# Attention output written head by head in 128 query columns, and turned back by one transposition

**Profiler page.** One profiled execution on the slowest core, in us unless ns is written; L12 is line 12 of the kernel. 1 busy time (PEld: TensorE's weight loads), 2 busy tenths in 40 slices (PEclk: granted clock), 3 DMA queues, 4 the chain that ended last, 5 costly groups with the idle time before them and its releaser, 6 DMA issues. The chain is left out here.

```text
span 852.8 us, 19213 instructions
## 1 busy us (share of the span) xinstructions
PE 759.7 (89%) x7487; PEld 543.7 (64%) x7487; DVE 518.9 (61%) x1622; ACT 450.8 (53%) x923; POOL 356.3 (42%) x318
## 2 busy tenths in 40 slices
PE   6999999999999999999999998628999888989983
PEld 3556666566666566666666665415988777878872
DVE  7887888988988988987887887611212112212210
ACT  5576586585585686676676673202434334424420
POOL 3000000032322322322322334563877877877877
PEclk9999999999999999999999998559999999999996
DMA  4941000001001000000000111113454555654533
GB/s 131 384 178 52 18 9 14 8 23 31 27 25 30 28 24 30 28 25 27 29 23 24 33 35 37 47 49 122 37 109 65 102 86 62 109 84 61 84 32 34
DMA packets 49124, 50.30 MB, mean 59 GB/s; under 512 B 5905, under 2 KB 39336, under 8 KB 48016
## 3 DMA queue, kind: packets, MB, share of 16 engines
q0 software_dynamic: 22528, 17.22, 14.2%
q1 hardware_dynamic: 26512, 31.93, 11.7%
HBM read 17.70 MB, written 31.59 MB: 58 GB/s over the span
## 5 line engine op out<-in xcount | busy, mean ns | idle before, releaser
L434 POOL DMA_INDIRECT out<-y_sb,xg x128 | 198.8, 1553 | 67.7 <-issue 53.5
L355 POOL DMA_INDIRECT slots_dram<-rows_sb,slot_id x128 | 125.9, 984 | 226.2 <-PE sT_ps L1122 189.0
L510 ACT ACTIVATE probsT<-sT_ps 128x1024 f32<-128x1024 f32 x128 | 132.2, 1033 | 59.9 <-PE sT_ps L1122 58.3
L677 DVE TRANSPOSE_TENSOR_REDUCE kmax<-sT_ps 128x32 f32<-128x1024 f32 x128 | 159.4, 1245 | 2.3 <-PE sT_ps L1105 1.9
L609 ACT ACTIVATE hT<-sT_ps 128x512 f32<-128x512 f32 x128 | 76.5, 598 | 151.5 <-PE sT_ps L1334 143.2
L1105 PE MATMUL sT_ps<-qbd,kT 64*128 64x256 f32 x1024 | 133.3, 380 | 0.0
L1042 DVE TENSOR_TENSOR y_sb<-o_ps,xg 128x256 f32<-128x256 f32 x32 | 13.6, 425 | 184.6 <-DMA out<-y_sb,xg 103.4
L1334 PE MATMUL sT_ps<-xT_hl,w_hl 128*128 128x512 f32 x384 | 101.4, 415 | 25.0 <-DVE xT_hl L1032 18.1
L372 POOL TENSOR_TENSOR xbias<-x_sb,bias_sb 128x256 f32<-128x256 f32 x32 | 23.3, 729 | 197.7 <-PE sT_ps L1122 197.7
L1105 PEld LDWEIGHTS sT_ps<-qbd,kT 64*128 64x128 f32 x1024 | 98.6, 191 | 9.8
L1334 PEld LDWEIGHTS sT_ps<-xT_hl,w_hl 128*128 128x128 f32 x384 | 73.1, 197 | 43.3 <-DVE xT_hl L1032 18.9
(11 more groups left out here) (169 smaller groups left out, 1112.9 us busy)
## 6 DMA issues: line engine op xcount, KB each, us to landing
slots_dram<-empty_rows SPq DMA_DIRECT2D x8, 1096.0 KB, 16.4
xg<-slots_dram SPq DMA_DIRECT2D x32, 274.0 KB, 4.4
out<-xbias SPq DMA_DIRECT2D x32, 128.0 KB, 1.8
w_sb<-in_L_ffn_w SPq DMA_DIRECT2D x16, 256.0 KB, 3.3
slots_dram<-rows_sb,slot_id POOLq DMA_INDIRECT x128, 2.4
out<-y_sb,xg POOLq DMA_INDIRECT x128, 3.3
out<-empty_rows SPq DMA_DIRECT2D x1, 1024.0 KB, 24.7
x_sb<-in_L_attn_x SPq DMA_DIRECT2D x1, 896.0 KB, 5.5
```

Source lines behind the costliest of these rows:

```text
L355: pool.indirect_dma_start(out=slots_dram, out_offset=bass.IndirectOffsetOnAxis(ap=slot_id[:, g % 2, k, j:j + 1].bitcast(U32), axis=0), in_ ...
L434: pool.indirect_dma_start(out=out, out_offset=bass.IndirectOffsetOnAxis(ap=xg[:, r, 4 * c + k, ROW - 1:ROW].bitcast(U32), axis=0), in_=y_s ...
L510: nc.scalar.activation(probsT[:, gp].rearrange("p b k h q -> p (b k h q)"), sT_ps[:, gp].rearrange("p b c -> p (b c)"), ACT.Exp).then_inc( ...
L677: nc.vector.tensor_reduce(kmax[:, u % 2, :], sT_ps[:, u % 2].rearrange("p b (c q) -> p (b c) q", q=32), AX.X, ALU.max, apply_transpose=Tru ...
```

**Timings so far.**

| | us |
|---|---|
| median of 3 runs | 856.26 |
| lowest, highest | 853.44, 856.49 |
| the profiled execution's own time | 854.53 |
| its span in the trace | 852.8 |
| PE (TensorE matmul) busy over the span | 759.7 (89%) |
| DVE (VectorE) busy | 518.9 (61%) |
| ACT (ScalarE) busy | 450.8 (53%) |
| POOL (GpSimd) busy | 356.3 (42%) |

**Computes.**

```python
def attn(x, Wq, Wk, Wv, Wo):          # x: 8 sequences x 1024 tokens x 128; 16 heads of width 8
    q, k, v = split_heads(x @ Wq), split_heads(x @ Wk), split_heads(x @ Wv)
    # each query sees itself and the 63 keys before it (window of 64)
    scores = einsum('bhld,bhlwd->bhlw', q, k_win) * 8 ** -0.5     # -inf before the start
    ctx = einsum('bhlw,bhlwd->bhld', softmax(scores), v_win)
    return ctx @ Wo

x = x + attn(layernorm(x), Wq, Wk, Wv, Wo)
# mixture of 8 experts, top 2 of a router's softmax, capacity 2048 rows each, 128 -> 512 -> 128 with gelu
x = x + moe(layernorm(x), w_router, w1, w2, bias)
```

**Patch.** The output columns of `weighted` in `u_ps` are ordered by half of the heads, head of the pair, block and query, where before they were ordered by block, half, head of the pair and query. After `weighted_T` a head's 128 queries are then the 128 partitions. `normalise` divides with two instructions over all 128 partitions and 64 elements each, and writes a dense [128, 128] tile; before it was two instructions over 64 partitions and 128 elements each, into a [128, 2, 128] tile whose other half stayed zero. `context_T` is one transposition, in place of two matmuls with a folding matrix (the sum of the identity's two halves). The rows of Wo are loaded in the order of the new columns, and the setting up of `ctx_sb` and `fold` goes.

```diff
-        ctx_sb = sb("ctx_sb", [P, 2, 2, HP * DH])
-        fold = sb("fold", [P, BLK])
+        ctx_sb = sb("ctx_sb", [P, 2, 2, 4, DH])
...
-                    at = two * HP + 4 * (j // 2 % 2) + 2 * (j // 4) + j % 2
+                    at = HP * (j // 2 % 2) + 4 * two + 2 * (j // 4) + j % 2
...
                 nc.vector.reciprocal(rden[:, :], o[:, :, 2 * DH]).then_inc(d_rden, 1)
                 dve.wait_ge(d_rden, g + 1)
-                for par in range(2):
-                    q = slice(par * BLK, (par + 1) * BLK)
-                    last = nc.vector.tensor_tensor(out=ctx_sb[q, :, par, :].rearrange("p b (j d) -> p b j d", d=DH),
-                                                   in0=o[q, :, par * DH:(par + 1) * DH].rearrange("p (b j) d -> p b j d", b=2),
-                                                   in1=rden[q, :].rearrange("p (b j) -> p b j", b=2).unsqueeze(3).to_broadcast([BLK, 2, HP, DH]),
-                                                   op=ALU.mult)
+                for h in range(2):
+                    heads = o_ps[:, :].rearrange("p (u h j c) -> p u h j c", u=2, h=2, c=STRIP)[:, :, h, :, h * DH:(h + 1) * DH]
+                    over = rden[:, :].rearrange("p (u h j) -> p u h j", u=2, h=2)[:, :, h, :].unsqueeze(3).to_broadcast([P, 2, 4, DH])
+                    last = nc.vector.tensor_tensor(out=ctx_sb[:, :, h, :, :], in0=heads, in1=over, op=ALU.mult)
...
-            nc.vector.memset(ctx_sb[:, :, :, :], 0.0)
-            nc.vector.tensor_tensor(out=fold[:, :], in0=ident[:, 0:BLK], in1=ident[:, BLK:P], op=ALU.add)
...
-                        last = mm(u_ps[STRIP * c:STRIP * (c + 1), (2 * blk + gp) * P:(2 * blk + gp + 1) * P],
+                        sums = u_ps[STRIP * c:STRIP * (c + 1), :].rearrange("p (u h b q) -> p u h b q", u=2, h=2, b=2)
+                        last = mm(sums[:, gp, :, blk, :],
...
             def context_T(g):
                 pe.wait_ge(s_ctx, g + 1)
-                for blk in range(2):
-                    last = mm(tail_ps[:, blk * BLK:(blk + 1) * BLK], ctx_sb[:, blk, :, :].rearrange("p h c -> p (h c)"),
-                              fold[:, :], start=True, stop=True)
-                last.then_inc(s_ctxT, 1)
+                nc.tensor.transpose(tail_ps[:, 0:P], ctx_sb[:, :, :, :, :].rearrange("p u h j d -> p (u h j d)"),
+                                    ident[:, :]).then_inc(s_ctxT, 1)
```

**Effect.** The kernel now needs 2.0% less time.

| | before | after |
|---|---|---|
| median of 8 runs each, us | 855.36 | 838.33 |
| lowest, highest | 853.44, 856.85 | 835.3, 840.7 |
| the profiled execution's own time | 854.53 | 837.97 |
| its span in the trace | 852.8 | 836.2 |
| PE busy over the span | 759.7 | 742.7 |

The ratio of the times is 0.9800, with a 95% interval of 0.9779 to 0.9822: 17.0 us less. In the kernel after, the division is on L704, `context_T` on L1141, `weighted_T` on L1136, and the subtraction `shifted` on L1118.

What follows compares the result with a forecast made beforehand. It took TensorE's order to set the pace in attention, with VectorE waiting in turn; between savings of 24 us (TensorE's whole) and 9 us (VectorE alone) it estimated 0.23 us per tile, 15 us, so 841 us, range 832 to 852.

Steps and rivals of the forecast that it cites:

- TensorE saves 0.37 us per tile: Right ahead of `shifted`: one transposition (0.29 us) replaces two folding products (0.66 us), 0.37 us less in each of 64 tiles.
- VectorE saves 0.14 us per tile: Right ahead of `shifts`: two divisions of 289 ns become two of about 218 ns, 0.14 us less per tile.
- TensorE's order sets the pace: In attention TensorE, busy 96.46 of 100 us, sets the pace; its whole saving, if gained, would be 24 us.
- the two wait for each other in turn: In attention, TensorE's saving counts only as far as VectorE (busy 83.81 of 100 us) can follow.
- 0.23 us per tile: Estimated net saving in each of 64 attention tiles, 15 us in all, between 9 us (VectorE alone) and 24 us (TensorE's whole).
- The new reads in runs of 8 elements and the split output could cost more: Reading `o_ps`, writing `weighted`: 0.1 us more per VectorE instruction, nothing gained on TensorE, 13 us more, 869 us; slower: chance 0.04.
- Start and experts stay as they are: Outside attention, the kernel's start and its experts part were expected to keep their times.

**Why the prediction came out as it did.**

The change took 17.0 us off, 855.36 to 838.33 us, and 15 us, to 841 us, had been forecast, with a range of 832 to 852. **The main cause of the measured outcome: the change shortens both engines' work in the same part of each tile by about the same amount, 0.33 us on TensorE and 0.35 us on VectorE, and the two bind in turn: in that part of a tile now one and now the other is the last to be ready.** The matmul that waits for both is the subtraction of the maxima (`shifted`): it comes right behind the turning (`context_T`) on TensorE, and needs `moving`, which VectorE makes behind the division. With the one transposition alone and the divisions in their old shape the time fell by 0.87% only, with the new divisions alone and the turning still done by two products by 0.77%, with both by 2.00%, and with both undone, but the new order of the columns kept, by nothing (ratio 1.0003, 0.9983 to 1.0023).

The sum can be drawn up from the traces. In the fourth of the eight sequences, of eight tiles each, the eight parts that hold normalisation and turning shrink by 2.70 us, 0.34 a tile. The other parts give 0.56 us back: in two of the eight tiles TensorE stands longer for VectorE (0.80 us in place of 0.52, and 0.40 in place of 0.19), whose unbroken row of statistics, layer norm and routing starts with scores that were not computed any sooner. What is left is 2.14 us (64.85 to 62.71), 0.27 a tile, and 64 x 0.27 = 17 us. That this meets the 17.0 us so closely is in part luck: the other sequences at full clock in both traces gained 2.3 to 2.6 us, and in the profiled executions the kernel after was 19.3 us ahead at the start of the experts, which then took 2.7 us longer.

That the forecast came so near is partly luck as well. It had somewhat too much for TensorE (0.37 for 0.33 us) and no term for what is given back, and on the other side less than half of VectorE's saving (0.14 for 0.35 us); these errors work against each other.

Point by point:

- *TensorE saves 0.37 us per tile.* Right in mechanism, slightly large: from the start of the turning to the start of the subtraction it is 0.59 us before and 0.26 after, 0.33 less. The forecast took the difference of two durations, 0.66 and 0.29 us, and the 0.66 us run on for 0.07 after the subtraction has started. With one f32 product over all 128 columns in place of the transposition it was 0.42 us, so half of this comes from one instruction in place of two, and half from its being a transposition. The Trainium skill, in "Perfetto Trace Analysis", section "Optimizing Tensor Performance", says to turn data by a transposition, not by a standard matmul; this kernel agrees, with 0.26 against 0.42 us, though the whole times (ratios 0.9800 and 0.9815) can't be told apart.
- *VectorE saves 0.14 us per tile.* This is the term that was mis-sized: it was 0.35 us. The forecast took the difference of two durations, 289 and 218 ns, twice. The durations were right (220 ns), but what binds is the distance of the starts. On the lower and then the upper half of the partitions, the second division began only when the first had ended, and the reduction behind it, back on partition 0, when the second had ended. When both divisions start on partition 0, the second and the reduction each begin before the one ahead has ended. With divisions of the old size both on partitions 0 to 63 the stretch from reciprocal to reduction fell from 0.91 to 0.70 us, and with the new ones it is 0.56 us: 0.21 us of the saving is this overlap, and 0.14 the smaller number of elements, which is just the term as forecast. The trace of before held the sign: its two divisions take 0.59 us together, twice their 289 ns with nothing overlapped, while a pair of full-partition instructions there takes 0.35 us, as in this line of it:

```profile
229.62 0.35 DVE L804 TENSOR_TENSOR r_oh<-r_oh,r_pos 128x64 f32<-128x64 f32 x2
```

The Trainium skill, in "VectorE: DVE Perf Modes", section "Two Vector instructions with no wait between them", has a rule for it: an instruction is held until all earlier ones have finished when it starts reading a memory in another group of 32 partitions than the last one that read it, or writing it in another than the last one that wrote it. These runs agree, with 0.91 us held and 0.70 us not held for the same sizes.
- *TensorE's order sets the pace, as its 96.46 busy us of 100 seemed to say.* Wrong as the main reading. A tile has two subtractions. The first, right behind the turning, starts within 0.12 us of the end of VectorE's `moving` in 25 of 64 tiles, the second in 54 of 64, before and after the change alike, and TensorE's saving alone gave 44% of the gain. TensorE's idle time, 3.5 us in 100, looks like little, but 3.1 us of it stand ahead of these subtractions, and where such a wait stands, be it of 0.13 us only, a saving on TensorE gains nothing. The forecast also said that the two wait for each other in turn and that in some tiles only VectorE's saving would count, which is right, and it kept the sum near the mark: some 0.33 us came off where TensorE was the last, and, unforeseen, 0.35 where VectorE was.
- *0.23 us per tile.* It was 0.27, namely 0.34 less the 0.07 given back. VectorE's saving is what sets the tiles in which it is the last: with 0.21 us saved on it, in the run with both old divisions on partitions 0 to 63, three such tiles shortened by 0.23 us each, and with 0.35 saved by 0.35. A saving of 0.14, as forecast, was not run.
- *The new reads in runs of 8 elements and the split output could cost more, and `shifted` could then wait for `moving`.* Neither cost anything that can be measured. With the split output and the new order of columns kept and all else undone the ratio was 1.0003, and the new divisions took 220 ns, where a like instruction took 218 before.
- *Start and experts stay as they are.* In the profiled executions the experts took 265.9 us before and 268.6 after, and 264.9 to 267.7 in the five experiments, with no change to them. Their granted clock was a little lower after, as the third number from the end tells, first of before and then of after:

```profile
586.90:852.80 265.90, 226.50 (x1536) 203.68 (x1536) 52.90 (x110) 96.06 (x163) 198.78 (x128) 0.96 0.50 76
```

```profile
567.60:836.20 268.60, 230.84 (x1536) 207.05 (x1536) 53.44 (x110) 96.31 (x163) 198.91 (x128) 0.94 0.49 75
```

That the clock makes the whole of the 2.7 us isn't shown: with the divisions alone changed it was 0.94 too, and the experts took 266.5 us. Over whole runs of the kernel after, the fastest (835.3 us) had a mean clock of 0.957 and the slowest (840.7) of 0.945, so the 3 to 5 us by which runs of one kernel differ go in part with the clock.

**What to carry to other kernels.**

A busy share of 96% doesn't make an engine the one that sets the pace: look at which wait ends last, tile by tile, and expect that a saving on one of two engines that bind in turn brings a part only, and on both possibly more than the sum of the parts (here 2.14 us a sequence against 0.90 and 0.77). Read the cost of an instruction of VectorE from the distance to the next start, not from its duration, and look for neighbouring instructions that start on different partitions. Where data of 128 rows is turned by f32 products, one instruction over all columns, and better a transposition, is worth arranging the data for (0.42 and 0.26 us here, against 0.59 for two products).

**What the runs showed of the hardware that was not expected.**

VectorE's overlap of neighbouring instructions depends on the partition on which they start. Two divisions of 64 partitions and 128 elements and the reduction behind them began 0.30 and 0.32 us apart (division to division, division to reduction) when the start went from 0 to 64 and back, and 0.21 and 0.20 us apart when all started on 0, with durations of 0.27 to 0.29 us either way.

The granted clock fell in the middle of dense work. With the divisions alone changed, TensorE was busy all through, and yet the first half of the seventh tile of one sequence took 5.44 us in place of 4.47:

```profile
388.00:390.00 2.00, 2.00 (x29) 1.51 (x28) 0.13 (x1) 1.76 (x3) 0.73 (x1) 1.00 0.00 0
390.00:392.00 2.00, 2.00 (x17) 1.20 (x18) 1.28 (x6) 0.37 (x2) 0.25 (x1) 0.52 0.11 35
392.00:394.00 2.00, 2.00 (x20) 1.14 (x20) 1.00 (x4) 0.06 (x1) 0.00 (x0) 0.62 0.00 0
```

The granted clock (the third number from the end) goes from 1.00 (2.4 GHz) to 0.52, near the lower level of 1.2 GHz, for some 3 us. In the last seven sequences of each of the seven traces, 49 in all, such a longer first half (5.15 to 5.44 us) stands 9 times, in six of the seven kernels, the one before the change among them, and always in the seventh tile: each costs 0.7 to 1.0 us. What TensorE did just ahead of it is the same each time, the two rows of products with the router's weights, 8 columns each; why the clock falls there in some sequences and stays in most, these runs don't show.
